# Experts in two parts: 104 slots for six batches, 40 for the other two, with the last routing and the reading of results between them

### Which function is being tuned?

```python
x = attention(x)                 # softmax(q q^T) v per batch, q and v from two pointwise products, plus x
t = x.reshape(8, 1024, 128)
t = t + ssm(layernorm(t))        # conv, scan over 1024 tokens, gated norm, output product
n = layernorm(t).reshape(-1, 128)
probs = softmax(n @ router_w.T)  # 8 experts
p, idx = top_k(probs, 2); p = p / (sum(p) + 1e-9)
y_e = (silu(n @ w1[e].T) * (n @ w3[e].T)) @ w2[e].T     # hidden size 341
t = t + sum over the two chosen experts of p * y_e
```

### What was edited?

The tokens of batches 0 to 5 and those of batches 6 and 7 get regions of their own in rows_by_expert and tables of their own: 104 slots and 40 slots. The first table is built in steps 1 to 4 after the last batch's attention, and its slots follow step 6. What is left of the last batch's routing (step 7 and four more) stands between slot groups 1 to 5, its 16 scatters between groups 6 to 13, the second table between slots 29 to 39. The first and the last groups of the loop over slots are unrolled for this. Beside groups 28 to 33 of the 36 the results of batches 0 to 5 are read, on the queue of the fetches, beside groups 30 to 35 they are added, and the stores of the first five follow one group later; batches 6 and 7 are read after the last slot. Reads, adds and stores go by half batches. The diff, cut to its core:

```diff
-    SLOTS = TOP * TILES + E
+    SPLIT = 6
+    PARTS = (SPLIT * NT, TILES - SPLIT * NT)
+    REGION = [tiles * P + P for tiles in PARTS]
+    FIRST_ROW = [0, E * REGION[0] + E * P]
+    COUNT = [TOP * tiles + E for tiles in PARTS]
+    FIRST_SLOT = [0, COUNT[0]]
+    SLOTS = sum(COUNT)
+    ROWS = FIRST_ROW[1] + E * REGION[1] + E * P
...
 
-            for i in range(TILES + 2 * NT - 1):
+            for i in range(TILES + NT - 1):
                 step(i // NT * NT, i % NT)
+
...
+        PIECES = {1: (TILES, 7), 2: (TILES + NT, 0), 3: (TILES + NT, 1), 4: (TILES + NT, 2), 5: (TILES + NT, 3)}
+        LATE_ROWS = {g: (2 * (g - 6), 2 * (g - 6) + 1) for g in range(6, 6 + NT)}
+        TABLE = {29: 0, 31: 1, 33: 2, 35: 3, 37: 4, 39: 5}
+        LEAD, TURN = 14, FIRST_SLOT[1] // GROUP - 1
+        GROUPS = SLOTS // GROUP
+        ADDS = {TURN + 5 + b: b for b in range(SPLIT)}
+        HALF = NT * C // 2
...
+        def slot_groups(eng, group, between):
+
+
+            for g in range(LEAD):
+                group(g * GROUP)
+                between(g)
+            with eng.Fori(LEAD * GROUP, (TURN - 1) * GROUP + 1, GROUP) as t:
+                group(t)
+            for g in range(TURN, GROUPS):
+                group(g * GROUP)
+                between(g)
...
+
+                sp.wait_ge(s("table_ready"), p_ + 1)
+                for c_ in range(TOP):
+                    sp.wait_ge(*rows_written(c_, (SPLIT - 1) * NT if p_ == 0 else TILES - NT))
+                sp.wait_ge(s("filled_up"), 16 * E * (p_ + 1))
...
+            sp.wait_ge(s("zt_saved"), 48)
+            fill_up(0, range(E))
+            rows_complete(0)
+            fetches(0)
+            with sp.Fori(GROUP, (LEAD + 2) * GROUP + 1, GROUP) as t:
+                fetches(t)
+            for g in range(LEAD + 3, LEAD + 7):
+                for j in range(GROUP):
+                    fetch(g * GROUP, j)
+                    if j % 2 == 1:
+                        fill_up(1, [2 * (g - LEAD - 3) + j // 2])
+            with sp.Fori((LEAD + 7) * GROUP, TURN * GROUP + 1, GROUP) as t:
+                fetches(t)
+            rows_complete(1)
+            for g in (TURN + 1, TURN + 2):
+                fetches(g * GROUP)
+            results_written(COUNT[0])
+            for g in range(TURN + 3, GROUPS):
+                fetches(g * GROUP)
+                b = g - (TURN + 3)
+                if b < SPLIT:
+                    if b >= len(Y01):
+                        sp.wait_ge(s("added"), 2 * (b + 1 - len(Y01)))
+                    for h in range(2):
+                        y_load(b, h)
+            results_written(SLOTS)
+            for b in range(SPLIT, TILES // NT):
+                sp.wait_ge(s("added"), 2 * (b + 1 - len(Y01)))
+                for h in range(2):
+                    y_load(b, h)
...
                         result(t + j, (j - 1) % 2, experts[j])
+            def between(g):
+
+                if g in PIECES:
+                    step(*PIECES[g])
+                if g == TURN - 1:
+                    pe.wait_ge(s("table_ready"), 2)
+            for name in ("gT_ready", "t_ready", "bnat_ready", "expD_ready", "nm_ready", "xdt_ready"):
+                pe.wait_ge(s(name), TILES)
             x_T(0, 0)
-            group(0)
-            with pe.Fori(GROUP, SLOTS - 2 * GROUP + 1, GROUP) as t:
-                group(t)
-            group(SLOTS - GROUP)
+            slot_groups(pe, group, between)
...
+            def store(b, h):
+
+                tiles = slice(b * NT + h * NT // 2, b * NT + (h + 1) * NT // 2)
+                act.dma_start(out.rearrange("(t p) c -> p t c", p=P)[:, tiles, :], T2[:, tiles, :]).then_inc(s("stored"), 16)
+
+            def between(g):
+
+                if g in PIECES:
+                    step(*PIECES[g])
+                if g == TURN - 1:
+                    act.wait_ge(s("table_ready"), 2)
+                if g - 1 in ADDS:
+                    act.wait_ge(s("added"), 2 * ADDS[g - 1] + 2)
+                    for h in range(2):
+                        store(ADDS[g - 1], h)
...
-            act.wait_ge(s("stored"), 16 * (TILES // NT))
+            for b in range(GROUPS - TURN - 6, TILES // NT):
+                for h in range(2):
+                    act.wait_ge(s("added"), 2 * b + h + 1)
+                    store(b, h)
+            act.wait_ge(s("stored"), 16 * 2 * (TILES // NT))
...
             SPREAD = {(3, 3): (0, 1), (4, 2): (2, 3), (5, 2): (4, 5, 6, 7), (7, 2): (8, 9, 10), (0, 2): (11, 12), (1, 2): (13, 14, 15)}
+            LATE = {(3, 3): (0, 1), (4, 2): (2, 3), (5, 2): (4, 5, 6, 7, 8), (6, 3): (9, 10, 11, 12), (7, 2): (13, 14, 15)}
...
-                    if there(base, -2 * NT if i > 2 else -3 * NT) and not (last_scatter and i > 2):
-                        for j in SPREAD.get((i, place), ()):
-                            scatter_rows(j)
+                    if b >= 0 and (b < TILES - 2 * NT or i > 2) and b < TILES - NT:
+                        for j in (SPREAD if b < TILES - 2 * NT else LATE).get((i, place), ()):
+                            scatter_rows(b, j)
...
-            with pool.Fori(0, SLOTS - GROUP + 1, GROUP) as t:
+            def group(t):
                 for j in range(GROUP):
                     put(t, j)
+
+            def between(g):
+
+                if g in PIECES and g > 1:
+                    step(*PIECES[g])
+                for j in LATE_ROWS.get(g, ()):
+                    scatter_rows(TILES - NT, j)
+            step(*PIECES[1])
+            slot_groups(pool, group, between)
...
+            def table_counts(p_):
+
...
+                then(ts(NTE[:], kept[:], pidx[:, 0:1], 1.0, ALU.add, ALU.add))
+                then(tt(CTE[:], kept[:], ebase[:, p_], ALU.subtract))
+                v.tensor_copy(ZI[:, p_], NTE[:]).then_inc(s("zi_ready"), 1)
+                dve.wait_ge(s("zi_ready"), p_ + 1)
+                then(ts(NTE[:], CTE[:], 1.0 / P, (P - 1) / P - 63.5 / P, ALU.mult, ALU.add))
+                then(v.tensor_copy(NTI[:], NTE[:]))
+                then(v.tensor_copy(NTE[:], NTI[:]))
...
+                then(tt(GE[p_][:], own[:, :, None].broadcast_to([P, n, E]), by(CTE), ALU.is_ge))
+                then(v.tensor_reduce(done, GE[p_][:], AX.X, ALU.add))
...
+                then(tt(GE[p_][:], GE[p_][:], by(NTE), ALU.mult))
+                then(v.tensor_reduce(tile, GE[p_][:], AX.X, ALU.add))
+                then(tt(tile, own, tile, ALU.subtract))
...
+                row = TB[:, 2, 0:n]
+                a, z = (0, TURN * GROUP) if p_ == 0 else (TURN * GROUP, SLOTS + 1)
+                then(v.tensor_copy(DIGS[:, a:z], EXPERT[:, DIGITS - 1 + a:DIGITS - 1 + z]))
+                for j in range(DIGITS - 2, -1, -1):
+                    then(stt(DIGS[:, a:z], DIGS[:, a:z], float(E), EXPERT[:, j + a:j + z], ALU.mult, ALU.add))
+                v.tensor_copy(TBI[:, 0, first:first + n], row)
+                then(v.tensor_copy(TBI[:, 1, a:z], DIGS[:, a:z]), True)
+                v.nop().then_inc(s("table_ready"), 1)
...
+                if base == TILES and i == 1:
+                    table_counts(0)
+                    table_firsts(0)
+                if base == TILES and i == 2:
+                    table_slots(0)
+                if base == TILES and i == 3:
+                    table_tiles(0)
+                if base == TILES and i == 4:
+                    table_experts(0)
+                    table_digits(0)
...
-            steps = Steps(dve, "table_steps", 0, 0, 1, 64)
-            then = steps.then
...
+                    if isinstance(t, int) and t // GROUP in ADDS:
+                        add(ADDS[t // GROUP], j)
+                    if isinstance(t, int) and t + j in TABLE:
+                        (table_counts, table_firsts, table_slots, table_tiles, table_experts, table_digits)[TABLE[t + j]](1)
...
+            def add(b, part):
+
+                y0, y1 = (Y01[b % len(Y01)][c_].rearrange("p t c -> p (t c)") for c_ in range(TOP))
+                t2 = T2[:, b * NT:b * NT + NT, :].rearrange("p t c -> p (t c)")
+                h = part % 2
+                cols = slice(h * HALF, h * HALF + HALF)
+                if part < 2:
+                    dve.wait_ge(s(f"y{b % len(Y01)}{h}_loaded"), 16 * TOP * (b // len(Y01) + 1))
+                    tt(y0[:, cols], y0[:, cols], y1[:, cols], ALU.add).then_inc(s("y_added"), 1)
+                else:
+                    dve.wait_ge(s("y_added"), 2 * b + h + 1)
+                    tt(t2[:, cols], t2[:, cols], y0[:, cols], ALU.add).then_inc(s("added"), 1)
...
+            slot_groups(dve, group, between)
+            for b in range(SPLIT, TILES // NT):
+                for h in range(2):
+                    add(b, h)
+                    add(b, h + 2)
...
```

More of the change, by code:

```diff
@@ L122, in conv_attn_ssm_moe @@
         ZT = XA[:].rearrange("p a t c -> p (a t) c")
-        ZI = sb("ZI", [P, E], mybir.dt.uint32)
+        ZI = sb("ZI", [P, 2, E], mybir.dt.uint32)
         pidx = sb("pidx", [P, 1])
@@ L127, in conv_attn_ssm_moe @@
```

(129 more changed lines are left out.)

62 lines of the change are left out of this document (20 added, 42 removed).

### What does the profiler show before the change?

The page is one execution under the profiler, slowest core; times in us unless marked ns, Lnnn a source line. Parts: engine busy times, 40 slices in busy tenths (PEclk is TensorE's granted clock), DMA queues, the critical chain, the costliest instruction groups (busy, mean ns, idle before and its releaser), DMA issues.

```text
span 1214.8 us, 29800 instructions
## 1 busy us (share of the span) xinstructions
PE 1060.8 (87%) x8280; PEld 978.3 (81%) x8281; DVE 838.7 (69%) x2991; ACT 744.9 (61%) x1869; POOL 611.1 (50%) x972
## 2 busy tenths in 40 slices
PE   3899999999999999999999999872199999999940
PEld 2679888888888888988988988761199999999940
DVE  3488889888988988988888888754344444444434
ACT  1567677677777777767767767532066666666520
POOL 7123443567467557557556567546444444444420
PEclk8999999999999999999999999885599999999975
DMA  7100000001001001000100000000222222222259
GB/s 224 32 1 27 11 1 28 8 21 41 11 23 38 13 23 35 12 27 10 36 21 15 21 11 15 14 9 29 60 60 63 61 65 61 63 64 61 61 139 302
DMA packets 73319, 55.21 MB, mean 45 GB/s; under 512 B 9941, under 2 KB 67837, under 8 KB 73213
## 3 DMA queue, kind: packets, MB, share of 16 engines
q1 hardware_dynamic: 55581, 32.15, 9.9%
q0 software_dynamic: 8448, 17.45, 4.4%
q10 hardware_dynamic: 9184, 4.33, 1.2%
HBM read 31.21 MB, written 23.22 MB: 45 GB/s over the span
## 4 chain that ended last, share of the span: by engine, by line
PE 60%; issue 12%; POOL 10%; DVE 9%; ACT 3%; DMA 3%; SPq 1%; ACTq 0%; POOLq 0%; DVEq 0%
PE pc L363 7%; PE pX L512 7%; PE pY L517 7%; PE pa L413 5%; PE pb L525 3%; PE pd L525 3%; PE pY L329 3%; PE pc L367 2%; DVE CV L1059 2%; PE pX L342 2%; PE pa L374 2%; POOL rows_by_expert L899 2%; PE pX L344 2%; PE pX L343 2%; PE pb L435 1%
## 5 line engine op out<-in xcount | busy, mean ns | idle before, releaser
L911 POOL DMA_INDIRECT results_by_choice<-YE,DIX x136 | 130.2, 957 | 169.3 <-ACT YE L706 161.4
L1324 DVE TENSOR_TENSOR V<-XT,pY 128x384 f32<-128x384 f32 x136 | 75.4, 554 | 141.1 <-ACT XT L697 119.1
L899 POOL DMA_INDIRECT rows_by_expert<-XA,SL x128 | 147.4, 1151 | 41.2 <-issue 36.8
L363 PEld LDWEIGHTS pc<-XDT,M 128*128 128x128 f32 x1024 | 125.3, 194 | 12.3 <-issue 8.0
L1059 DVE SCALAR_TENSOR_TENSOR CV<-XBC,cw,CV 128x256 f32<-128x256 f32 x288 | 132.0, 512 | 0.0
L363 PE MATMUL pc<-XDT,M 128*128 128x64 f32 x1024 | 123.9, 275 | 5.0 <-DVE CT L1065 5.0
L413 PE MATMUL pa<-V,PT 128*128 128x128 f32 x1024 | 127.6, 278 | 0.0
L413 PEld LDWEIGHTS pa<-V,PT 128*128 128x128 f32 x1024 | 119.8, 192 | 2.3 <-issue 0.3
L839 POOL TENSOR_TENSOR YG<-Y,SZ 128x256 f32<-128x256 f32 x64 | 46.6, 728 | 139.7 <-DVE Y L1093 125.6
L1070 DVE TENSOR_REDUCE NM<-pX 128x1 f32<-128x1024 f32 x64 | 78.0, 1219 | 54.8 <-PE pX L344 53.2
L512 PE MATMUL pX<-TA,XBC 128*128 128x128 f32 (+1 forms) x816 | 114.3, 276 | 1.3 <-ACT XBC L693 0.7
(11 more groups left out here) (265 smaller groups left out, 2874.9 us busy)
## 6 DMA issues: line engine op xcount, KB each, us to landing
GX<-rows_by_expert SPq DMA_DIRECT2D x136, 65.0 KB
XT<-in_xT_dram SPq DMA_DIRECT2D x8, 512.0 KB, 4.0
X<-in_x_dram SPq DMA_DIRECT2D x16, 256.0 KB, 3.0
W<-results_by_choice SPq DMA_DIRECT2D x8, 512.0 KB, 8.7
out_dram<-T ACTq DMA_DIRECT2D x8, 512.0 KB, 6.8
results_by_choice<-YE,DIX POOLq DMA_INDIRECT x136
rows_by_expert<-XA,SL POOLq DMA_INDIRECT x128
W<-in_w1T_dram SPq DMA_DIRECT2D x1, 1364.0 KB
```

Source lines behind the costliest of these rows:

```text
L363: mm(pc[:, 64 * h:64 * h + 64], M[:, h, :], XDT[:, e % 2, HD * h:HD * h + 64], start=h == 0, stop=False, skip_group_check=True)
L899: g.indirect_dma_start(xg, bass.IndirectOffsetOnAxis(ap=SL[:, j // NT, j % NT:j % NT + 1], axis=0), XA[:, j // NT, j % NT, :], None).then_ ...
L911: g.indirect_dma_start(yg, bass.IndirectOffsetOnAxis(ap=DIX[:, j, :], axis=0), YE[:, j, :], None).then_inc(s(f"ye{j}_scattered"), 16)
L1324: tt(HT[:, par].rearrange("p k t -> p (k t)"), SH[:, par, :], pY[:, 512 * par:512 * par + HP3], ALU.mult).then_inc(s("hh_ready"), 1)
```

### What were the times without the change?

| | us |
|---|---|
| median of 3 runs (lowest to highest) | 1213.07 (1212.02 to 1215.37) |
| the profiled execution | 1216.53 |
| its span in the trace | 1214.8 |
| busy in the span: PE | 1060.8 (87%) |
| DVE (VectorE) | 838.7 (69%) |
| ACT (ScalarE) | 744.9 (61%) |
| POOL (GpSimd) | 611.1 (50%) |

### What was predicted before the run?

Once slots start, TensorE was taken as the bound, at 2.1 us a slot; idle stretches lay before and after. 1213 - 37 + 17 + 8 + 3 - 27 = 1177 us, range 1160 to 1198 us 8 times in 10.

### What happened to the run time?

The edit saved 2.7% of the run time.

The changed kernel took 1181.81 us, the median of 4 runs (1179.12 to 1183.21), beside 1214.22 us (1212.02 to 1217.13; 4 runs, one more than in the table ahead) for the kernel before: a ratio of 0.9729, 95% interval 0.9699 to 0.9759. The profiled execution took 1182.91 us with a span of 1181.1 us, 33.7 us less than the span before (1214.8).

A forecast was written before the change was run, and what follows sets the result against it.

The forecast's parts named there:

- the first slot near 838 us, 37 us sooner: Start of the slots: with the first table moved into the last SSM steps, the first slot starts near 838 us, -37 us.
- 5 of the first table's about 10 us on VectorE: Last SSM steps: of the first table's about 10 us on VectorE, 5 were estimated to delay these steps.
- eight more slots, 17 us: Slots: 144 instead of 136, at 2.1 us each on TensorE, add 17 us.
- 8 us for the pieces of routing and the second table between the slots: Slots: routing pieces and second table use VectorE's idle half, but engines wait for each other inside them, estimated +8 us.
- 3 us for the reads beside the slots: Slots: loads of results stand in the queue of the slots' fetches, which run four slots ahead, estimated +3 us.
- an end of about 19 us instead of 46, 27 us less: End: 2.1 of 8.4 MB read and 1.6 of 4.2 stored stay behind the last slot; about 19 us, not 46: -27.
- The forecast's worst case, 1222 us: Slots: routing waits stop them for most of 30 us, fetches lag about 5 us in six groups; slower by over 0.3%: 0.05.

### Why the prediction came out right, and which terms missed

**The main cause.** The kernel is 32.4 us faster (1214.22 to 1181.81) because two stretches in which TensorE stood idle now run beside the slots, and that gain is more than the longer slots cost. In the profiled spans the slots begin 35.5 us earlier, the end after the last scatter is 28.4 us shorter, and the stretch between is 30.2 us longer: -33.7. Undone alone, the reading of results beside the slots gave the time back by 19.8 us (1201.63), and the routing between the slots by 9.2 us (1191.04).

**Forecast, the first slot near 838 us, 37 us sooner:** it came at 839.6, 35.5 sooner. The size was right, but one step in it failed. The forecast let 5 of the first table's about 10 us on VectorE delay the SSM steps; the runs show all of it. With the table built behind the last tile the same steps take 50.7 us instead of 61.0, and built there the table takes 10.3 us. In a chain that passes through VectorE several times in each step, VectorE's idle time was its wait for others, not free room. What made up for it was luck: the forecast's 838 lies 3.4 us after a last T2 delayed by those 5 us, yet the first slot hangs only on its rows and starts 0.4 us before the last T2 is written, straight behind TensorE's last SSM product.

**Forecast, eight more slots, 17 us:** 8 x 2.11 = 16.9, as the undisturbed slots show.

**Forecast, 8 us for the pieces of routing and the second table between the slots:** slots 9 to 42 lost 6.7 us. With the routing moved ahead of the slots TensorE waited 15.8 us for it and these slots lost 0.8; between them the routing cost 6.5, part of it two ScalarE table loads of 1.28 us.

**Forecast, 3 us for the reads beside the slots:** mis-sized, 6.4 us. Four reads of 256 KB issued in a row stand ahead of the next fetch in one queue, and TensorE waited 5.0 us for rows. With one read behind each fetch there was no such wait and the kernel took 1176.28 us, at a DMA share as high as 0.87. That each fetch may run four slots ahead was not enough: the last fetch ahead of one group of reads was issued at 1105.01 us for a slot that starts at 1109.40, two slots later, because VectorE copies the row weights out of a buffer some 4 us after its slot's start. The fetch behind the reads is then issued late, and took 3.0 to 5.0 us to land instead of 1.8.

**Forecast, an end of about 19 us instead of 46, 27 us less:** 17.4 instead of 45.8. With all reads back behind the slots it is 43.5, so 26.1 us are the overlap; the 2.3 that are left can be the reading by half batches.

**The forecast's worst case, 1222 us,** routing that stops the slots for most of its own length and 5 us lost in each of six groups, did not come: 6.7 us in all for the first with the second table, about 1 us a group for the second.

The terms as measured, -35.5 + 16.9 + 13.0 (all that the slots took beyond 2.11 us, less the 2.7 of before) - 28.4 = -34.0, agree with the difference of the spans within 0.3 us. The total came within 5 us of the forecast 1177 in part by luck, as the table cost the SSM steps twice what was forecast and the first slot came 0.4 us ahead of the last T2 instead of 3.4 us behind it.

### What carries over to other kernels?

Work moved under a busy engine is priced by where it lands: between the slots, on engines at half load, 16 us of routing cost 6.5, while a table of 10.3 us in a chain of waits from engine to engine cost all of its 10.3, although VectorE looked idle there. Before a bulk read shares a queue with fetches that an engine waits for, cut it and put one piece behind each fetch; here what stood ahead of the fetch mattered more than the total load. Where an engine has filled its wait with other work, as GpSimd with its scatters, moving that work behind the wait does not make it free.

### What did the runs show of the hardware that had not been expected?

Moving five of GpSimd's scatters, about 1.27 us each, behind one product brought the first slot 3.7 us forward and still made the kernel 7.1 us slower: GpSimd idled 4.2 us in their old place, and the fifth slot then waited 10.4 us for the first scatter of results to land. The DMA engines carried 242 GB/s at a share of 0.87 beside the slots without one wait of TensorE for rows when each read followed one fetch, while with four reads in a row, at 193 GB/s and 0.67 in the same 10 us of the changed kernel, TensorE waited 5.0 us in all. A table of some 10 us in four stretches, put where VectorE had idle time, made the steps around it longer by 10.3 us. And the executions of one kernel, the one with the table behind the last tile, differed by 5 to 7 us with the mean granted clock (1186.05 us at 0.975, 1190.9 to 1192.9 us at 0.964 to 0.967); what set the clock in them was not tried.
